# Low parts, routing weights and slot selections made by GpSimd, and an earlier crowding flag

### What is the reference?

```python
x = x + xattn(ctx, ctx, layernorm(x), wi, Wo, bo)
x = x + attn(layernorm(x), qK, qV, kK, kV, vK, vV, pK, pV, fK, fV)
# ffn(layernorm(x), w12, w3, gate_w), with 256 rows, width 512, 8 experts, hidden width 1024:
scores = jnp.einsum('btd,ed->bte', x, gate_w)
topk_scores, topk_idx = jax.lax.top_k(scores, 2)
topk_probs = jax.nn.softmax(topk_scores, axis=-1)
total_probs = jnp.sum(jax.nn.one_hot(topk_idx, E) * topk_probs[..., None], axis=-2)
h12 = jnp.einsum('btd,ehd->bteh', x, w12)
hidden = jax.nn.silu(h12[..., :H]) * h12[..., H:]
expert_out = jnp.einsum('bteh,edh->bted', hidden, w3)
x = x + jnp.sum(total_probs[..., None] * expert_out, axis=-2)
```

### What was edited?

Three pieces of VectorE's work move to GpSimd: the low parts of the routed rows, the routing weights with their split, and the selections of experts 2 to 7 (VectorE keeps those of experts 0 and 1). VectorE keeps the sum and the reciprocal that the weights are made of, now ahead of the first expert. The flag now follows the first two selections directly.

```diff
@@ GpSimd
+            for st in range(ST):
+                pool.wait_ge(ev("rows_high"), st + 1)
+                pool.tensor_tensor(row_lo[:, st, :], hln[:, st, :], row_hi[:, st, :].bitcast(F32), ALU.subtract).then_inc(ev("rows_low"), 1)
...
+            pool.wait_ge(ev("chosen_ready"), 1)
+            for n in range(2):
+                pool.tensor_scalar(hot[n], rank, float(n), None, ALU.is_equal).then_inc(ev("router_steps"), 1)
+            pool.wait_ge(ev("sel_ready"), 1)
+            for e in range(2, E):
+                for st in range(ST):
+                    last = pool.tensor_scalar(sel[:, st, e, :], slot_id[:], place[:, st, e:e + 1], None, ALU.is_equal)
+                if e == 3:
+                    pool.wait_ge(ev("second_ready"), 2)
+                    pool.tensor_tensor(second, second, first, ALU.mult).then_inc(ev("router_steps"), 1)
...
+                    pool.tensor_copy(route_split[:, :, :, 0], route).then_inc(ev("router_steps"), 1)
+                    pool.wait_ge(ev("router_steps"), 9)
+                    pool.tensor_tensor(route_split[:, :, :, 1], route, route_split[:, :, :, 0].bitcast(F32),
+                                       ALU.subtract).then_inc(ev("route_parts"), 1)
+            last.then_inc(ev("sel_ready"), 1)
@@ VectorE
             select(0)
             select(1).then_inc(ev("sel_ready"), 1)
-            rows_low(0)
-            rows_low(1)
             dve.wait_ge(ev("counted"), 2)
             then(dve.tensor_reduce(most, T6[:, 256 + ST * E:256 + (ST + 1) * E], AX.X, ALU.max))
             dve.tensor_scalar(flag[:], most, float(CAP), None, ALU.is_gt).then_inc(ev("flag_ready"), 1)
...
-            def weights():
+            def shares():
                 dve.wait_ge(ev("second_ready"), 1)
-                for n in range(2):
-                    then(dve.tensor_scalar(hot[n], rank, float(n), None, ALU.is_equal))
                 then(dve.tensor_scalar(both, second, 1.0, None, ALU.add))
-                then(dve.reciprocal(first, both))
...
+                dve.reciprocal(first, both).then_inc(ev("second_ready"), 1)
...
                 for i in range(4, 10):
                     low(e, b, i)
-                    if first and i == 7:
-                        weights()
-                        then(dve.tensor_copy(route_split[:, :, :, 0], route))
-                        dve.tensor_tensor(route_split[:, :, :, 1], route, route_split[:, :, :, 0].bitcast(F32),
-                                          ALU.subtract).then_inc(ev("route_parts"), 1)
-                    if first and i == 9:
-                        for n in range(2, 5):
-                            select(n)
...
                 low(0, 0, 3)
+                shares()
                 sparse_expert(0, 0, first=True)
-                for e in range(5, E):
-                    last = select(e)
-                last.then_inc(ev("sel_ready"), 1)
                 sparse_expert(1, 1)
```

More of the change, by code:

```diff
@@ L509, in _ @@
             pool.wait_ge(ev("h_added"), ST)
-            pool.memset(tie_won, 1.0).then_inc(ev("tie_steps"), 1)
-            pool.wait_ge(ev("tie_steps"), 1)
+            pool.memset(tie_won, 1.0).then_inc(ev("router_steps"), 1)
+            pool.wait_ge(ev("router_steps"), 1)
             pool.affine_select(out=tie_won, in_=tie_won, compare_op=ALU.is_ge, fill=0.0, base=-1,
-                               pattern=[[0, ST], [1, E], [-1, E]], channel_multiplier=0).then_inc(ev("tie_steps"), 1)
+                               pattern=[[0, ST], [1, E], [-1, E]], channel_multiplier=0).then_inc(ev("router_steps"), 1)
@@ new lines, in _, with wide @@
+            for st in range(ST):
+                pool.wait_ge(ev("rows_high"), st + 1)
+                pool.tensor_tensor(row_lo[:, st, :], hln[:, st, :], row_hi[:, st, :].bitcast(F32), ALU.subtract).then_inc(ev("rows_low"), 1)
+            def wide(col):
+                return col.unsqueeze(2).broadcast_to([P, ST, E])
+            pool.wait_ge(ev("chosen_ready"), 1)
+            for n in range(2):
+                pool.tensor_scalar(hot[n], rank, float(n), None, ALU.is_equal).then_inc(ev("router_steps"), 1)
@@ new lines, in _ @@
+            pool.wait_ge(ev("sel_ready"), 1)
[5 more added lines that the diff above has]
+                    pool.tensor_tensor(second, second, first, ALU.mult).then_inc(ev("router_steps"), 1)
+                    pool.wait_ge(ev("router_steps"), 4)
+                    pool.tensor_tensor(hot[0], hot[0], wide(first), ALU.mult).then_inc(ev("router_steps"), 1)
+                    pool.wait_ge(ev("router_steps"), 5)
+                    pool.tensor_tensor(hot[1], hot[1], wide(second), ALU.mult).then_inc(ev("router_steps"), 1)
+                    pool.wait_ge(ev("router_steps"), 7)
+                    pool.tensor_tensor(route, hot[0], hot[1], ALU.add).then_inc(ev("router_steps"), 1)
+                    pool.wait_ge(ev("router_steps"), 8)
+                    pool.tensor_copy(route_split[:, :, :, 0], route).then_inc(ev("router_steps"), 1)
+                    pool.wait_ge(ev("router_steps"), 9)
+                    pool.tensor_tensor(route_split[:, :, :, 1], route, route_split[:, :, :, 0].bitcast(F32),
+                                       ALU.subtract).then_inc(ev("route_parts"), 1)
@@ L2113, in _ @@
             then(dve.tensor_tensor(lead, of_others(logits), over_others(logits), ALU.subtract))
-            dve.wait_ge(ev("tie_steps"), 2)
+            dve.wait_ge(ev("router_steps"), 2)
             then(dve.scalar_tensor_tensor(out=before_it, in0=lead, scalar=0.0, in1=tie_won, op0=ALU.is_equal, op1=ALU.mult))
@@ L2118, in _ @@
             dve.tensor_scalar(chosen[:], rank, 2.0, None, ALU.is_lt).then_inc(ev("chosen_ready"), 1)
-            def rows_low(st):
-                dve.wait_ge(ev("rows_high"), st + 1)
-                dve.tensor_tensor(row_lo[:, st, :], hln[:, st, :], row_hi[:, st, :].bitcast(F32), ALU.subtract).then_inc(ev("rows_low"), 1)
             then(dve.tensor_reduce(top, logits, AX.X, ALU.max))
@@ L2152, in gathered_first_low @@
                 dve.tensor_copy(xg[:, 1, 2 * a:2 * a + 2, :].rearrange("p k t -> p (k t)"), (bank[1], T6)[a]).then_inc(ev("xg_low"), 1)
-            def wide(col):
-                return col.unsqueeze(2).broadcast_to([P, ST, E])
-            def weights():
+            def shares():
                 dve.wait_ge(ev("second_ready"), 1)
-                for n in range(2):
-                    then(dve.tensor_scalar(hot[n], rank, float(n), None, ALU.is_equal))
                 then(dve.tensor_scalar(both, second, 1.0, None, ALU.add))
-                then(dve.reciprocal(first, both))
[L2163 to L2166, removed]
+                dve.reciprocal(first, both).then_inc(ev("second_ready"), 1)
             dve.wait_ge(ev("flag_ready"), 1)
@@ L2273, in _ @@
                 gathered_first_low(1)
-                weights()
+                shares()
+                dve.wait_ge(ev("route_parts"), 1)
                 for e in range(2):
```

### What did one profiled run look like?

How to read it: one execution, slowest core, us unless ns; L and a number is a source line. 1 busy time by engine, 2 the same in 40 slices (tenths; PEclk the granted TensorE clock), 3 DMA queues, 4 the chain that set the end, 5 groups by cost and what they waited for, 6 DMA issues and landing times.

```text
span 538.8 us, 11302 instructions
## 1 busy us (share of the span) xinstructions
PE 506.0 (94%) x4322; PEld 349.0 (65%) x4322; DVE 418.4 (78%) x703; ACT 330.0 (61%) x645; POOL 37.5 (7%) x116
## 2 busy tenths in 40 slices
PE   5889999999999999889998999899799999999995
PEld 2434544454454547669766777687688888888875
DVE  2378777777877788778475876998898998999994
ACT  2644554554456463656474647877578778778772
POOL 4000111101110000000312000000000000000000
PEclk9999999999999999999999999999899999999998
DMA  8969989888986800246320403559787997895001
GB/s 325 349 252 386 397 323 347 326 319 320 381 321 231 311 2 4 75 192 221 139 79 9 150 0 153 188 220 335 278 297 274 364 348 252 337 360 185 1 0 43
DMA packets 35939, 122.48 MB, mean 227 GB/s; under 512 B 2609, under 2 KB 2609, under 8 KB 31282
## 3 DMA queue, kind: packets, MB, share of 16 engines
q1 hardware_dynamic: 35602, 121.27, 60.7%
q10 hardware_dynamic: 288, 0.52, 0.3%
HBM read 121.26 MB, written 0.52 MB: 226 GB/s over the span
## 4 chain that ended last, share of the span: by engine, by line
PE 73%; DVE 13%; ACT 5%; issue 3%; DVEq 0%; POOL 0%; ACTq 0%
PE score_banks L1214 14%; PE bank L529 13%; PE bank L1250 7%; PE score_banks L561 7%; PE bank L576 6%; PE score_banks L808 2%; DVE w_split L1898 2%; PE bank L545 2%; DVE w_split L2042 2%; PE score_banks L991 2%; ACT xprobs L1296 1%; PE bank L770 1%; PE score_banks L1015 1%; PE score_banks L1138 1%; PE bank L1223 1%
## 5 line engine op out<-in xcount | busy, mean ns | idle before, releaser
L1296 ACT ACTIVATE xprobs<-score_banks,small 128x512 f32<-128x512 f32 (+1 forms) x104 | 67.8, 663 | 88.4 <-DVEq L1761 75.3
L1898 DVE TENSOR_TENSOR w_split<-arena,w_split 128x1024 fp32r<-128x1024 f32 x96 | 113.7, 1219 | 5.9 <-ACT w_split L1451 4.2
L1451 ACT ACTIVATE w_split<-arena 128x1024 fp32r<-128x1024 f32 x96 | 100.6, 1060 | 13.9 <-PE score_banks L1214 8.9
L529 PE MATMUL bank<-arena,wi_sb 128*64 128x512 f32 (+1 forms) x400 | 91.4, 598 | 6.2 <-DMA arena<-in_ctxT 6.2
L1214 PE MATMUL score_banks<-w_split,xg 128*128 128x512 f32 x384 | 89.1, 390 | 0.0
L1770 DVE STREAM_TRANSPOSE xprobsT<-xprobs 128x1024 f32<-128x1024 f32 (+1 forms) x52 | 61.4, 1183 | 33.2 <-ACT xprobs L1296 32.1
L1214 PEld LDWEIGHTS score_banks<-w_split,xg 128*128 128x128 f32 x384 | 71.6, 188 | 16.1 <-DVE w_split L1898 0.7
L1742 DVE TENSOR_REDUCE small<-score_banks 128x2 f32<-128x1024 f32 (+1 forms) x52 | 57.4, 1142 | 12.2 <-PE score_banks L561 12.1
L529 PEld LDWEIGHTS bank<-arena,wi_sb 128*64 128x64 f32 x400 | 26.8, 138 | 55.1 <-issue 54.1
L561 PE MATMUL score_banks<-k_full,hT 64*32 64x256 f32 (+1 forms) x1664 | 49.0, 367 | 2.7 <-ACT xprobs L1296 2.6
L1250 PE MATMUL bank<-w_split,hidT 128*128 128x512 f32 x168 | 41.1, 401 | 0.9 <-DVE hidT L2205 0.9
(11 more groups left out here) (361 smaller groups left out, 764.2 us busy)
## 6 DMA issues: line engine op xcount, KB each, us to landing
arena<-in_ctxT SPq DMA_DIRECT2D x24, 2048.0 KB, 8.6
arena<-in_w12T SPq DMA_DIRECT2D x32, 1024.0 KB, 5.6
arena<-in_w3T SPq DMA_DIRECT2D x16, 1024.0 KB, 6.0
arena<-in_fKT SPq DMA_DIRECT2D x4, 1024.0 KB, 7.3
arena<-in_fV SPq DMA_DIRECT2D x4, 1024.0 KB, 5.3
arena<-in_Wo SPq DMA_DIRECT2D x1, 2048.0 KB
arena<-in_ctxT SPq DMA_DIRECT2D x4, 256.0 KB, 4.9
arena<-in_kKT SPq DMA_DIRECT2D x1, 1024.0 KB, 11.7
```

The lines of the kernel that those rows point to most:

```text
L529: last = pe.matmul(kp_bank[p][DH * h:DH * (h + 1), 0:half], wi_sb[:, k, :], tokens[:, h * half:(h + 1) * half], start=(k == 0), stop=(k == ...
L1296: act.activation(xprobs[:, qb, 0:2 * width].rearrange("p (h n) -> p h n", h=2), score_banks[:, 2 * p:2 * p + 2, 256 * q:256 * q + width], ...
L1451: act.activation(w_split[:, i % 4, 0, :], raw, ACT.Copy).then_inc(part_high, 1)
L1898: return dve.tensor_tensor(w_split[:, i % 4, 1, :], raw, w_split[:, i % 4, 0, :].bitcast(F32), ALU.subtract)
```

### What were the times without the change?

| | before |
|---|---|
| time, median of 3 runs | 541.46 us (540.64 to 542.77) |
| span of the profiled execution | 538.8 us |
| TensorE matmul busy | 506.0 us (94%) |
| TensorE weight load busy | 349.0 us (65%) |
| VectorE busy | 418.4 us (78%) |
| ScalarE busy | 330.0 us (61%) |
| GpSimd busy | 37.5 us (7%) |
| TensorE's share of the chain that ended last | 73% |
| VectorE's share of that chain | 13% |

### What happened to the run time?

The edit hardly moved the run time (-0.34%).

The changed kernel takes 539.95 us (median of 22 runs, 537.34 to 540.77), the kernel before 542.05 us (22 runs, 540.11 to 543.08): a ratio of 0.9966, 95% interval 0.9956 to 0.9977. By the ratio that is a gain of 0.34%, about 1.8 us (the two medians lie 2.1 us apart), where 4.6 us were forecast.

What follows compares the result with a forecast made beforehand. TensorE was taken to pace the experts, nearly always waiting for VectorE around the change; savings of about 0.65, 2.8, 0.9 and 0.25 us sum to 4.6, so 541.46 - 4.6 = 536.9 us, between 535.4 and 539.0 us.

Steps and rivals of the forecast that it cites:

- the earlier flag: Router's end: TensorE's second gather follows the flag, now ahead of the low parts, and begins about 0.28 us earlier.
- the earlier low rows: Low half of gathered rows, for which the first expert waits 0.38 us, copied a microsecond earlier; with the flag about 0.65 us.
- the pause ahead of the first transposition: First expert: TensorE's 3.56 us standstill until the gate is done shrinks to some 0.75 us, 2.8 us saved.
- the down product: First expert: 24 matmuls after the pause took 6.79 us against 5.72 later; without the pause about 0.9 us returns.
- the second expert: Taking the other six selections off VectorE stops them delaying this expert's low parts, worth about 0.25 us.
- Moving the low parts to GpSimd: Router: two 1.27 us subtractions on GpSimd run about 363.6 to 366.2, two microseconds before TensorE wants them.
- The strongest way to a slower kernel: Router: GpSimd slows VectorE by sharing memory access, low rows arrive late, ending near 544 us; slower by over 0.5%: 0.04.
- GpSimd was to finish the weights and selections several microseconds early: Sparse experts: GpSimd's weights and selections are due several microseconds later than it should finish them.

### Why was the prediction wrong?

The forecast was 536.9 us, between 535.4 and 539.0 us; the kernel took 539.95 us, and gained 1.8 us where 4.6 were forecast.

The main cause of the small gain: GpSimd's two subtractions of 128x512, which make the low parts of the routed rows, run at the same time as VectorE's ranking of the experts, and two of VectorE's small operations, which have two SBUF inputs, are held until they end: 1.40 and 1.25 us instead of 0.29 us each. The ranking takes 3.75 us instead of 1.67, and the gather and the first expert wait for it. With those subtractions alone put back on VectorE the kernel took 0.9932 of the time before (537.73 us), about 3.7 us gained instead of 1.8; with those alone on GpSimd and nothing else moved, 1.0018 (543.11 us). With the subtractions cut into eight pieces the held operations took 0.58 and 0.43 us, each ending 0.14 us behind a piece, and the kernel took 0.9928 (538.07 us).

Apart from that cost the sum was nearly right. In the first profile the gains come to 4.9 us, where 4.6 were forecast: 0.8 us from the earlier flag and the earlier low rows, 2.85 us from the pause ahead of the first transposition, 1.07 us in the down product and 0.23 us in the second expert. The two held operations take 2.08 us of it away, and about 2.85 us are left. The timed gain is a microsecond smaller: in a second profile of the same kernel TensorE's clock was at half in the gather, and 1.34 us were left.

Point by point:

- **Moving the low parts to GpSimd was to cost nothing; it cost 2.08 us in the ranking.** This is the step that failed. The subtractions were costed rightly (1.27 us each forecast, 2.57 us for both) and finished in time; what they do to the engine beside them while they run stood in the sum at nothing. Subtractions and ranking begin within 0.2 us of each other (363.23 and 363.05 us): VectorE makes the normalised rows right ahead of the ranking, and the first of them, through ScalarE's high part, starts GpSimd.
- **The router was to begin the first expert's work 0.65 us earlier.** The earlier flag did give 0.61 us (4.60 us instead of 5.21 from the ranking's end to the first weight loads) and the low rows about 0.2 us more; but with the 2.08 us ahead of it the first expert began 1.47 us later than before, and 3.0 us later in the second profile.
- **The strongest way to a slower kernel was named as just this sharing of the access to memory**, with 544 us, so that it would eat the whole gain. The mechanism was right, its size was not: it took about 2 of the 4.9 us, and the low rows did not arrive late. The Trainium skill says in "GPSIMD Engine Reference", section "Key points", that GpSimd shares its SBUF interfaces with VectorE, with contention for VectorE instructions in a 2-port perf mode or with two SBUF inputs. The trace agrees for the second kind: 1.40 against 0.29 us with two inputs, while a reduction with one input kept its 0.29 us beside a busy GpSimd.
- **The pause ahead of the first transposition was to shrink by 2.8 us**: it went from 3.56 to 0.71 us, 2.85 us less. Right.
- **The down product was to gain 0.9 us**: 6.79 to 5.72 us between the two profiles. But the reason given, that the pause brings the slow matmuls, was not shown to hold, so that the number came out is in part luck: with the subtractions alone moved, a pause of 3.39 us was followed by 5.70 us. Behind the pause of the kernel before the granted clock was 0.74 and 0.69 over two stretches of 3 us, behind the other pause it was 1.00. So the pause does not always bring the slow matmuls; how often it does, these runs do not show.
- **The second expert was to gain 0.25 us**: 11.11 to 10.88 us from its first loads to the loads behind its gated hidden product (393.45 to 404.56, and 390.42 to 401.30), 0.23 us. Right.
- **GpSimd was to finish the weights and selections several microseconds early**: that held for the selections, but with the weights it had 1.06 us to spare. Beside VectorE's low parts of 1.19 us each, GpSimd's operations on 2 or 16 elements a partition last 1.08 to 1.25 us; where three of them began while VectorE was idle, in a second profile, they took 0.20 to 0.21 us.

What the clock does with the lost time is one reason for the spread between executions. In two profiles TensorE waited 2.08 us for the ranking at full clock, and the gather behind it ran at half clock (1.85 and 1.91 us for its halves in one, 2.05 and 1.63 us in the other, instead of about 1.2); in the other profile of the changed kernel the half clock fell on filler matmuls, and the gather was at full speed. Why it falls at the one place or the other is not settled by these runs.

### What carries over to other kernels?

Before work goes to an idle GpSimd, look not only at whether it will be done in time but at what VectorE does in that very stretch: if that is a chain of small operations with two SBUF inputs on the critical path, each of them can wait for a whole GpSimd instruction. Put such work where VectorE is not on the path, as the weights and selections were here, or cut it into short instructions: eight pieces of 128 columns brought 0.9928 of the time before where two of 512 brought 0.9966. And when you estimate how long small GpSimd operations will take, look at what VectorE runs beside them: here operations of 0.20 us lasted over 1 us each beside VectorE's of 1.19 us, and most of the slack was gone.

### What did the runs show of the hardware?

- VectorE's two-input operation beside GpSimd's subtractions is not slowed in proportion, it is held to the end of GpSimd's instruction: 1.40 and 1.25 us behind instructions of some 1.3 us, and 0.58 and 0.43 us behind pieces of some 0.46 us, where it takes 0.29 us alone. In both runs each ends about 0.14 us after the end of one of GpSimd's instructions.
- It works in both directions: GpSimd's operations of 0.20 us last up to 1.25 us beside VectorE's of 1.19 us.
- An operation with one SBUF input lasted longer too, in the run with pieces: the comparison that makes `chosen` took 0.41 us instead of 0.17, while the reduction ahead of it was not held. It ended 0.03 us after a piece; what sets it apart from the reduction no run here shows.
- A half-clock stretch of TensorE of some 3 us lay at a different place in different executions: behind the pause in the first expert before, under the filler matmuls of the ranking in the first profile after, in the gather in the second.
- The mean granted clock of an execution goes with its time: the 25 runs of the kernel before took 540.30 to 540.78 us at 0.994 and 0.995, 541.37 to 542.58 us at 0.991 and 0.992, and 542.80 to 543.33 us at 0.988.
